# Second feed-forward of a two-layer transformer step: down products turned, nine planes ahead of the routing weights, filler products on TensorE

### What is the reference?

```python
logits = xf @ gate_weight.T
scores = sigmoid(logits)
sfc = scores + e_score_correction_bias
group_scores = sfc.reshape(T, 8, 4).max(-1)
_, gidx = top_k(group_scores, 4)
masked = where(smask, sfc, 0.0)              # smask: the experts of the four picked groups
_, topk_idx = top_k(masked, 6)
tw = take_along_axis(scores, topk_idx, 1)
tw = tw / (tw.sum(-1, keepdims=True) + 1e-20) * 2.5
combine = zeros((T, 32)).at[arange(T)[:, None], topk_idx].add(tw)
...
g = xf @ gu[:I].T ; u = xf @ gu[I:].T        # for each of 32 experts, I = 64
routed += c[:, None] * (silu(g) * u @ dn.T)
...
shared_out = (silu(xf @ shared_gate_w.T) * (xf @ shared_up_w.T)) @ shared_down_w.T
out = x + routed + shared_out
```

### Which lines change?

Five things change. The list of steps places the gate and up products of nine planes (before: four) ahead of the weights' transposes, and GpSimd multiplies nine planes (before: seven). Each plane's gated product has a slot of its own, in buffers that are free by then, so that no slot is waited for. The down products of the first 13 planes take the weights as the stationary operand and all 256 tokens as the moving one, and add features x tokens into a second PSUM bank; ScalarE copies that sum out, and two products with the identity add it, turned, into the first bank ahead of the last plane. The other four planes' down products stay as they were. Behind Wo, TensorE makes 28 products of 512 columns of zeros, whose result nobody reads, into a bank that is free; VectorE fills the zeros at the start of the kernel.

```diff
--- before.py
+++ after.py
@@ -98,10 +98,9 @@
     return max((m for m in range(n) if slots[m] == slots[n]), default=None)
 
 
-FU_SLOTS = 8
-EARLY = 7
-AHEAD = 4
-ROUTE_STEPS = 4
+EARLY = 9
+TURNED = 13
+SPINS = 28
 
 
 ORDER_TEXT = """
@@ -124,13 +123,13 @@
     other.k_rows other.k_high/0 other.k_low/0 other.k_high/1 late.attn/4 late.attn/5 other.k_norm other.k_low/1
     other.v_rows late.attn/6 set.split/9 other.k_turn/0 other.k_turn/1 late.attn/7 late.attn/8 late.attn/9
     late.attn/10 late.attn/11 late.attn/12 late.attn/13 late.attn/14 late.attn/15 late.attn/16 late.attn/17
-    late.wo_first late.attn/18 set.split/10 set.split/11 late.wo late.no_norm set.split/12 late.z_norm late.z_turn
+    late.wo_first late.attn/18 set.split/10 set.split/11 late.wo set.spin late.no_norm set.split/12 late.z_norm late.z_turn
     late.route late.pick/0 late.gate_up/0 late.pick/1 late.gate_up/1 late.gate_up/2 late.gate_up/3 late.pick/2
-    late.pick/3 late.comb1_turn late.gate_up/4 late.down/0 late.gate_up/5 late.down/1 late.gate_up/6 late.down/2
-    late.down/3 late.down/4 late.gate_up/7 late.down/5 late.gate_up/8 late.down/6 late.gate_up/9 late.down/7
-    late.gate_up/10 late.down/8 late.gate_up/11 late.down/9 late.gate_up/12 late.down/10 late.gate_up/13 late.down/11
-    late.gate_up/14 late.down/12 late.gate_up/15 late.down/13 late.gate_up/16 late.down/14 late.down/15 late.down/16
-    late.down/17 late.ffn_back
+    late.pick/3 late.gate_up/4 late.gate_up/5 late.gate_up/6 late.gate_up/7 late.gate_up/8 late.comb1_turn
+    late.down/0 late.gate_up/9 late.down/1 late.gate_up/10 late.down/2 late.gate_up/11 late.down/3 late.gate_up/12
+    late.down/4 late.gate_up/13 late.down/5 late.gate_up/14 late.down/6 late.gate_up/15 late.down/7
+    late.gate_up/16 late.down/8 late.down/9 late.down/10 late.down/11 late.down/12 late.down/13 late.down/14
+    late.down/15 late.down/16 late.down/17 late.ffn_back
 """
 
 
@@ -300,7 +299,15 @@
 
         q16 = slab[IN_E][:, 0:NT * INNER].bitcast(F16).rearrange("p (t h d) -> p t h d", t=NT, d=2 * D1)
 
-        fu = slab[IN_E][:, 0:FU_SLOTS * SH].rearrange("p (k t) -> p k t", t=SH)
+        fu_homes = [slab[IN_E][:, :], hT[:, :, :, :].rearrange("p h j s -> p (h j s)"),
+                    kf[:, :, :].rearrange("p t i -> p (t i)")]
+
+        def fu(k):
+            home, slot = divmod(k, EP // 2)
+            return fu_homes[home][:, slot * SH:(slot + 1) * SH]
+
+        yT = qf[:, 0, 0:SH]
+        idle_src = sb("idle_src", [P, 512], F16)
         vc = sb("vc", [P, H1, DV])
         qks = sb("qks", [P, D1])
         shift, mb = sb("shift", [P, 1]), sb("mb", [P, 1])
@@ -320,7 +327,7 @@
         PV = [[bank(g, RS), bank(g, TR)] for g in range(GROUPS)]
         OUT_TURN = bank(1, SB_)
         GATE_PS, UP_PS = [bank(0, SA), bank(0, SB_)], [bank(0, RS), bank(1, TR)]
-        WEIGHT_PS, FFN_PS = [bank(1, SA), bank(1, SB_)], bank(1, RS)
+        WEIGHT_PS, FFN_PS, FFN_T = [bank(1, SA), bank(1, SB_)], bank(1, RS), bank(0, TR)
 
         def both(src, k):
             return src[:, (k % 2) * SH:(k % 2 + 1) * SH]
@@ -371,7 +378,7 @@
                              "qB_ready"))
         sim_psum, exp_done, pv_done, group_psum, arow_ready, aT_psum, aT_ready, sig_ready = (sem(n) for n in (
             "sim_psum", "exp_done", "pv_done", "group_psum", "arow_ready", "aT_psum", "aT_ready", "sig_ready"))
-        lno_ready = sem("lno_ready")
+        lno_ready, idle_ready, yT_ready = sem("lno_ready"), sem("idle_ready"), sem("yT_ready")
         g_psum, u_psum, w1_psum, silu_ready, u_copied, early_gated, u_gated, act_ready, ffn_psum, y_ready = (
             sem(n) for n in ("g_psum", "u_psum", "w1_psum", "silu_ready", "u_copied", "early_gated", "u_gated",
                              "act_ready", "ffn_psum", "y_ready"))
@@ -439,7 +446,12 @@
                 return mm(dst, stat_parts[1], mov_parts[0], start=False, stop=True)
 
             def set_up(name):
-                if name == "fold_w":
+                if name == "spin":
+
+                    pe.wait_ge(idle_ready, 1)
+                    for _ in range(SPINS):
+                        mm(FFN_PS, idle_src[:, 0:P], idle_src[:, :], start=True, stop=True)
+                elif name == "fold_w":
                     pe.wait_ge(slab_in[IN_A], 16)
                     mm(bank(1, RS)[:, 0:P], W("sa_wv"), W("sa_oT"), start=True, stop=True).then_inc(fold_psum, 1)
                 elif name == "fold_bias":
@@ -741,10 +753,19 @@
                     p = k - 1
                     if p >= 0:
                         pe.wait_ge(act_ready, p + 1)
+                        if p < TURNED:
+                            mm(one(FFN_T), W("downT", p), fa[:, p % 3, :], start=(p == 0), stop=(p == TURNED - 1))\
+                                .then_inc(ffn_psum, 1)
+                            return
+                        if p == PLANES - 1:
+
+                            pe.wait_ge(yT_ready, 1)
+                            for t in range(NT):
+                                mm(FFN_PS[:, tile(t)], yT[:, tile(t)], ident, start=False, stop=False)
                         for t in range(NT):
                             last = mm(FFN_PS[:, tile(t)], fa[:, p % 3, tile(t)],
                                       W("downT", p) if p < EP else W("sh_downT"),
-                                      start=(p + t == 0), stop=(p == PLANES - 1 and t == NT - 1))
+                                      start=(p == TURNED and t == 0), stop=(p == PLANES - 1 and t == NT - 1))
                         last.then_inc(ffn_psum, 1)
 
             for stream, step in ORDER:
@@ -907,6 +928,9 @@
                     if k < EARLY:
                         act.wait_ge(u_psum, k + 1)
                         copy(fu_copy[:, k % 2, :], one(UP_PS[k % 2]), DS).then_inc(u_copied, 1)
+                elif step == ("down", TURNED + 1):
+                    act.wait_ge(ffn_psum, TURNED)
+                    copy(yT, one(FFN_T)).then_inc(yT_ready, 1)
 
             act.dma_start(slab[IN_I], slabs_in[IN_I]).then_inc(slab_in[IN_I], 16)
             act.dma_start(ctx_rows[:, :], ctx_in).then_inc(ctx_in_sb, 16)
@@ -1013,7 +1037,7 @@
                 elif name == "gate_up" and k < EARLY:
                     pool.wait_ge(u_copied, k + 1)
                     pool.wait_ge(silu_ready, k + 1)
-                    g.tensor_tensor(fu[:, k % FU_SLOTS, :], fg[:, k % 2, :], fu_copy[:, k % 2, :], ALU.mult)\
+                    g.tensor_tensor(fu(k), fg[:, k % 2, :], fu_copy[:, k % 2, :], ALU.mult)\
                         .then_inc(early_gated, 1)
 
 
@@ -1344,9 +1368,7 @@
                 elif name == "gate_up" and k >= EARLY:
                     dve.wait_ge(silu_ready, k + 1)
                     dve.wait_ge(u_psum, k + 1)
-                    if k >= FU_SLOTS:
-                        dve.wait_ge(act_ready, k - FU_SLOTS + 1)
-                    v.scalar_tensor_tensor(fu[:, k % FU_SLOTS, :], one(UP_PS[k % 2]), DS, fg[:, k % 2, :],
+                    v.scalar_tensor_tensor(fu(k), one(UP_PS[k % 2]), DS, fg[:, k % 2, :],
                                            ALU.mult, ALU.mult).then_inc(u_gated, 1)
                 elif name == "down" and k < PLANES:
                     if k >= 3:
@@ -1354,14 +1376,15 @@
                     dve.wait_ge(*gated_plane(k))
                     if k < EP:
                         dve.wait_ge(w1_psum, k + 1)
-                        ins = v.tensor_tensor(fa[:, k % 3, :], one(WEIGHT_PS[k % 2]), fu[:, k % FU_SLOTS, :], ALU.mult)
+                        ins = v.tensor_tensor(fa[:, k % 3, :], one(WEIGHT_PS[k % 2]), fu(k), ALU.mult)
                     else:
-                        ins = v.tensor_copy(fa[:, k % 3, :], fu[:, k % FU_SLOTS, :])
+                        ins = v.tensor_copy(fa[:, k % 3, :], fu(k))
                     ins.then_inc(act_ready, 1)
                 elif name == "ffn_back":
                     dve.wait_ge(ffn_psum, PLANES)
                     v.tensor_tensor(Y[:, :], FFN_PS[:, 0:SH], X[:, LATE, :], ALU.add).then_inc(y_ready, 1)
 
+            v.memset(idle_src[:, :], 0.0).then_inc(idle_ready, 1)
             for stream, step in ORDER:
                 if stream == SETUP:
                     set_up(*step)
```

### What does the profiler show before the change?

One profiled execution on the slowest core, in us unless ns is written; L12 is line 12 of the kernel. 1 busy time (PEld: TensorE's weight loads), 2 busy tenths in 40 slices (PEclk: granted clock), 3 DMA queues, 4 the chain that ended last, 5 costly groups with the idle time before them and its releaser, 6 DMA issues.

```text
span 163.3 us, 2367 instructions; the slowest of 8 cores (158.5 to 163.3 us)
## 1 busy us (share of the span) xinstructions
PE 131.3 (80%) x825; PEld 95.9 (59%) x825; DVE 85.3 (52%) x276; ACT 74.2 (45%) x150; POOL 60.2 (37%) x84
## 2 busy tenths in 40 slices
PE   0399996688549787989978899999952198999993
PEld 0174533567347564846555688899952075677772
DVE  2485459673995766433899236000125566445452
ACT  3012141732530445035797679977844076312210
POOL 3326006599493344060628405900054415500000
PEclk9999999999996999557999999999996556999999
DMA  5998995000000000000000000000000000000000
GB/s 145 239 316 296 392 257 218 0 4 2 0 0 0 0 4 2 0 0 0 2 0 4 0 0 0 4 0 0 4 0 0 0 0 0 2 4 0 0 2 32
DMA packets 2076, 7.89 MB, mean 48 GB/s; under 512 B 528, under 2 KB 1088, under 8 KB 1680
## 3 DMA queue, kind: packets, MB, share of 16 engines
q1 hardware_dynamic: 1728, 7.64, 14.4%
q10 hardware_dynamic: 336, 0.10, 0.3%
HBM read 7.61 MB, written 0.13 MB: 47 GB/s over the span
## 4 chain that ended last, share of the span: by engine, by line
PE 40%; DVE 9%; POOL 6%; issue 2%; ACT 2%; DVEq 0%; ACTq 0%
PE PS L639 9%; PE PS L745 7%; PE PS L596 3%; PE PS L437 3%; PE PS L438 3%; PE PS L439 3%; POOL s_nnk L993 2%; PE PS L693 2%; PE PS L739 2%; POOL s_nnq L999 2%; PE PS L694 2%; PE PS L659 1%; POOL s_rstd L978 1%; DVE s_nrm L1154 1%; PE PS L635 1%
## 5 line engine op out<-in xcount | busy, mean ns | idle before, releaser
L978 POOL TENSOR_TENSOR s_rstd<-s_ve,s_mhalf 128x2 f32<-128x2 f32 x14 | 10.0, 711 | 23.3 <-DVE s_ve L1149 23.1
L883 ACT ACTIVATE s_pr<-PS,s_shift,s_rnk 128x256 f32<-128x256 f32 x32 | 16.2, 561 | 3.6 <-PE PS L694 3.4
L639 PEld LDWEIGHTS PS<-s_vt,s_pr 128*128 128x128 f32 x128 | 15.8, 191 | 1.1 <-issue 0.3
L639 PE MATMUL PS<-s_vt,s_pr 128*128 128x65 f32 x128 | 16.4, 271 | 0.1
L596 PE MATMUL PS<-s_slab,s_eg 128*128 128x128 f32 x64 | 12.6, 331 | 2.6 <-DVE s_eg L1248 2.4
L426 PE MATMUL PS<-s_slab,s_nrm 128*128 128x128 f32 x22 | 6.1, 372 | 9.2 <-DVE s_nrm L1154 9.2
L825 ACT ACTIVATE s_er<-PS,s_slab 128x256 f32<-128x256 f32 x16 | 7.5, 472 | 13.1 <-PE PS L439 8.5
L596 PEld LDWEIGHTS PS<-s_slab,s_eg 128*128 128x128 f32 x64 | 10.2, 226 | 5.3 <-DVE s_eg L1248 4.9
L906 ACT ACTIVATE s_er<-PS 128x256 f32<-128x256 f32 x17 | 6.5, 384 | 14.3 <-PE PS L439 13.4
L971 POOL TENSOR_SCALAR s_gbuf<-s_gbuf 128x512 f32<-128x512 f32 (+1 forms) x9 | 5.4, 600 | 18.2 <-ACT s_gbuf L761 17.7
L745 PE MATMUL PS<-s_slab,s_pr 128*128 128x128 f32 x68 | 11.8, 299 | 0.0
(11 more groups left out here) (234 smaller groups left out, 321.4 us busy)
## 6 DMA issues: line engine op xcount, KB each, us to landing
s_gbuf<-slab SPq DMA_DIRECT2D x1, 2176.0 KB, 17.8
s_slab<-slab SPq DMA_DIRECT2D x1, 1360.0 KB, 20.8
s_slab<-slab SPq DMA_DIRECT2D x1, 1024.0 KB, 12.0
s_slab<-slab SPq DMA_DIRECT2D x1, 768.0 KB, 7.9
s_RW<-rows SPq DMA_DIRECT2D x1, 532.0 KB, 6.2
s_slab<-slab SPq DMA_DIRECT2D x1, 516.0 KB, 9.7
s_slab<-slab SPq DMA_DIRECT2D x1, 404.0 KB, 4.5
s_X<-x SPq DMA_DIRECT2D x2, 128.0 KB, 3.5
```

The costliest lines, as they stand in the source:

```text
L639: last = mm(PV[g][t][:, h % HG * DV:(h % HG + 1) * DV], both(pr[:, n % SLOTS, :], j)[:, tile(t)], vt[:, 2 * kp + j, h, :], start=False, st ...
L883: last = nc.scalar.activation(both(pr[:, k % SLOTS, :], j), both(SIM[SIM_BANK[k]], j), ACT.Exp, bias=shift[:, :], scale=rnk[:, hf, t, hd:h ...
L978: g.tensor_tensor(rstd[:, s, :], ve[:, s, :], mhalf[:, 0:NT], ALU.pow).then_inc(rstd_ready[s], 1)
```

### How fast was the old version?

| | |
|---|---|
| span of the eight cores | 158.5 to 163.3 us |
| TensorE busy on core 5 | 131.3 us, 80% of the span |
| Wo ends, the norm's transposes begin, the weights' transposes begin | 123.91, 129.63, 137.54 us |
| from the weights' transposes to the last down product (137.54 to 160.72 us) | 23.18 us, TensorE busy 23.18 us, granted clock 1.00 |
| GpSimd's product of gate and up, one plane | 0.725 us |
| granted clock from 126.5 to 131.7 us | 0.50 |

### What did the forecast say?

TensorE was taken to bound the last stage. Terms -1.0 - 3.75 + 1.7 + 0.9 = -2.2 us, the 0.9 being 1.8 hold-up less 0.9 given back, plus 0.6 us of saved waits, gave 162.4 us, range 159.8 to 165.3.

### Did it help?

Slower: a run takes 0.57% more time than it did.

The changed kernel took 166.16 us (median of 20 runs) against 165.21 us (20 runs) before: a ratio of 1.0057, 95% interval 1.0029 to 1.0085. It is no faster, and by a small margin slower. Some executions take longer, with a lower granted clock on the four cores of one die; a ratio and its interval leave them out, a median does not, and of the seven runs of the kernel before in the session of the first four experiments six are of this kind. The profiled execution took 165.49 us; its slowest core is core 0, with a span of 163.7 us, and it is core 0 whose rows are shown.

A forecast was written before the change was run, and what follows sets the result against it.

The forecast's parts named there:

- 1.8 us of hold-up by the idle products: Behind Wo: idle products last 7.5 us, some 3 us of them at half clock, so the norm's transpose comes 1.8 us later.
- 0.9 us given back by the full clock: Behind the idle products: the short products then run at full clock and give 0.9 us back.
- 1.7 us of delay by the nine planes: Nine planes paced by GpSimd at 0.73 us or more each: weights' transposes 1.7 us later than the picks allow.
- 1.0 us for turned products: Down products: 0.10 us less for each of 13 planes, minus 0.3 us for turning back; net gain 1.0 us.
- 3.75 us for five planes moved: Behind the weights' transposes: eight planes of gate and up products remain instead of thirteen, 5 x 0.75 = 3.75 us less.
- 0.6 us of waits: Between the first planes behind the picks: some 0.6 us of waits saved besides.
- The estimate of 0.44 us for one: A turned down product, two passes over 256 columns instead of four over 128, takes 0.44 us instead of 0.54.
- turning the sum back: Cost of turning the down products' sum back, claimed as 0.3 us.

The follow-up runs named there:

- the first four experiments: Kernel before with the new order alone, 165.27 us; with idle products alone, 167.55 us; changed kernel with 13 planes turned, 165.97 us; with weights' transposes two planes earlier, 165.04 us.

### Why was the prediction wrong?

It forecast 162.4 us and a gain of 2.8 us; the changed kernel took 166.16 us, 0.6% more than before. The stage from the end of Wo (the attention's output product) to the end of the kernel, where all of the change acts, takes 39.70 us on average over the eight cores of a profile instead of 39.59.

**The main cause: what is saved behind the weights' transposes is less than half of the forecast, and it is lost again ahead of them.** Behind them the stage is 2.20 us shorter (23.95 instead of 26.15 us). Ahead of them, the norm's transposes come 1.24 us later behind Wo, since the idle products outlast the wait that they fill (6.2 to 7.7 us of products, a wait of 5.2 us), and the weights' transposes another 1.06 us later, since they stand behind nine planes whose pace ScalarE and GpSimd set. Both losses were shown by taking them away. With 14 idle products instead of 28 the norm's transposes came 5.22 us behind Wo instead of 6.52, and the stage took 38.69 us. With the weights' transposes two planes earlier they came 7.79 us behind the norm's instead of 9.23, and the stage took 38.58 us.

**Ahead of the transposes the prediction was nearly right, in part by luck.** It counted 1.8 us of hold-up by the idle products (1.24 measured), 0.9 us given back by the full clock (0.37: the picks, the VectorE chain that yields the routing weights, are ready 7.74 us behind the norm's transposes instead of 8.11) and 1.7 us of delay by the nine planes (1.43: the weights' transposes start 1.49 us behind the picks instead of 0.06). The sum is 2.6 us against 2.30 measured; the first two terms are each off by half a microsecond, in opposite directions.

**The step that failed is the saving behind them: 1.0 us for turned products, 3.75 us for five planes moved, 0.6 us of waits, 5.35 us in all; measured were 2.20 us.**

- *Turned products are not cheaper.* The estimate of 0.44 us for one came from the mean durations of two groups, 390 ns and 299 ns, with the same overlap taken off both. The 390 ns belong to products of another stage; the turned ones measured 431 ns. From start to start a turned product takes 0.54 us and the two halves 0.54 to 0.55 us. Only two planes were turned, because a constant was set a second time under the same name, but with all 13 turned the stage behind the transposes was 23.85 us instead of 23.95. The Trainium skill ("FP8 and Floating Point Precision", section "TensorE Precision Notes") says that true FP32 makes 4 passes through the array; by that, 256 columns at once and twice 128 columns cost the same, and the starts agree: 0.54 against 0.55 us. What is left of the term is its cost, turning the sum back: 0.45 us (160.04 to 160.49) instead of 0.3.
- *Five planes moved are worth less than five planes' products.* On the slowest cores the last down product ends 21.31 us (139.79 to 161.10) behind the weights' transposes instead of 23.18, 1.87 us less. Of the 3.75 us, about 1.0 is idle time: the products of plane 4 used to fill the wait for the copy of the turned weights, and now nothing does (1.33 us, of which TensorE is busy for 0.30). Another 0.4 goes to planes with a down product alone, which take 0.85 us (153.48 to 154.33) against 0.75 for the same work in the loop, and of which there are seven instead of three. With the 0.45 us for turning the sum back, 3.75 - 1.03 - 0.4 - 0.45 = 1.87 us, the measured difference. That the copy of the weights stands in ScalarE's queue behind the silu of plane 8 was not read from the list of steps; it could have been.
- *The waits counted as saved, 0.6 us,* were not there: TensorE was busy for all of the 23.18 us between the weights' transposes and the last down product.

The mean saving of 2.20 us is larger than 1.87 because two of the eight cores of the kernel before took 27.3 us for this stage instead of 25.8: their granted clock had fallen to 0.50 again behind the wait for the picks, which no core of the changed kernel shows.

**Twenty-eight idle products raise the clock and give nothing for it; fourteen do give something.** With the new order and none of them the planes ran at a granted clock of 0.57 for the first 5.8 us, and the weights' transposes came 10.41 us behind the norm's; with 28 of them 9.23 us. That is 1.18 us back for 1.30 us of hold-up (6.52 against 5.22 us). With 14 it is 0.90 us back (9.51 us) for no hold-up (5.22 us). With the old order 28 of them cost 1.7 us on the stage: TensorE then finishes its four planes early, waits 2.40 us for the picks, and on seven of eight cores the granted clock falls to 0.50 again.

**What stays open.** The stage accounts for 0.1 us of the 0.95 us between the medians. Within one profile the cores come to the end of Wo up to 5.8 us apart (118.9 to 124.7 us in the changed kernel), the time is that of the slowest, and one profile of each kernel does not tell how the slowest core is drawn. That this part of the difference comes from there was not shown. Nor was it shown that a shorter stage makes the kernel faster than the one before: with 14 idle products the stage is 0.9 us shorter than before, and the ratio of the times, 0.9946 to 1.0071, leaves the sign open. No run had 14 idle products and the earlier transposes together.

### What carries over to other kernels?

Moving work ahead of a wait pays only until that work itself becomes what is waited for: put the step that ends the wait (here two transposes and a small copy) at the place in every engine's queue where its data is ready, and leave work behind it to fill its latency. Filler products have to end before the data that they bridge arrives, at the lower clock too: here the norm was ready at 129.84 us, and its transposes began at 130.56, behind the last of 28 fillers; with 14 fillers, begun at half clock, they waited for the norm alone. What an instruction costs an engine whose instructions overlap is the distance between starts, and not the mean duration.

### What did the runs show of the hardware?

- An f32 product of 256 columns took as long from start to start as two of 128 columns (0.54 against 0.55 us between other products, 0.63 against 0.64 us between weights' products), although its two instructions last 431 ns each and the four of the other two products 299 ns each.
- The same 28 idle products took 6.2 us on cores at full clock and up to 7.7 us on others of the same execution. The Trainium skill ("TensorE: Matmul & The Clock Gate", Part 1) lists two states of this clock, an idle one at 1.2 GHz and a busy one at 2.4 GHz; these traces agree, with granted clocks of 0.50 and 1.00 on either side of each step.
- With the old order and 28 idle products, a wait of 2.40 us for the picks at full clock was followed by a fall of the granted clock to 0.50 on seven of eight cores, and by none on the eighth. In the kernel before, waits of 1.87 and 2.00 us on two cores were followed by such a fall, and one of 2.09 us on a third was not. The length of this wait alone did not decide it.
